# The MLP's up bias loaded early, and its first two gelus done at the end of the layer before

## What was changed

`b1_part` gets memory of its own that is there from the first layer on, and `b1` is loaded at the first layer's start, behind the output weights. In the last entry, behind `up_middle`, a new step `gelu_middle` makes gelus 0 and 1 of the first pair on ACT, in the spare buffer `pr[0]`, and rounds them into the last 256 columns of `up` (rows k = 0 and 1), which unit 14 fills later. DVE makes their low halves at the end of `split_middle`. SP loads unit 4 in the last entry (its own `begin_middle`), as soon as unit 0 is split. In the MLP the first pair skips gelus 0 and 1; ACT and DVE split unit 3 at f = 0, unit 4 at f = 1, units 5 and 6 behind gelu 2, and from then on one unit a step as before. SP starts the MLP with `b2`, and its unit loads begin with unit 5.

```diff
+        b1_part = top.enter_context(nc.sbuf_tensor("b1_part_m", [P, FC, 1], F32))
...
+        def load_b1(sp):
+            with nc.allow_non_contiguous_dma(reason="2048 bias values, one per partition and chunk"):
+                sp.dma_start(b1_part[:, :, :], b1.rearrange("(c p a) -> p c a", p=P, a=1))\
+                    .then_inc(begun["b1_loaded"], 16)
...
             do["up_middle"]()
+            do["gelu_middle"]()
...
                     load_weights(WEIGHTS["out"])
+                    load_b1(sp)
+
+                    def begin_middle():
+                        staging.load(sp, m0 + staging.SLOTS)
...
+                def gelu_middle():
+                    act.wait_ge(begun["b1_loaded"], 16)
+                    for f in range(2):
+                        act.wait_ge(begun[f"J_full{f}"], 1)
+                        nc.scalar.activation(pr[0][:, f, 0:2 * R], J[f][:, 0:2 * R], ACT.Gelu_apprx_tanh,
+                                             bias=b1_part[:, f, :]).then_inc(begun[f"J_taken{f}"], 1)
+                        act.wait_ge(begun[f"J_taken{f}"], 1)
+                        nc.scalar.activation(first_gelu(up, f)[0], pr[0][:, f, 0:2 * R], ACT.Copy)\
+                            .then_inc(begun["g_hi"], 1)
...
                 def split_middle():
                     for u in range(1, BEGUN):
                         staging.take_lo(nc, dve, m0 + u, begun_targets[m0 + u])
+                    for f in range(2):
+                        hi, lo = first_gelu(up, f)
+                        dve.wait_ge(begun["g_hi"], f + 1)
+                        nc.vector.tensor_tensor(lo, pr[0][:, f, 0:2 * R], hi.bitcast(F32), ALU.subtract)\
+                            .then_inc(begun["g_split"], 1)
...
+def first_gelu(up, f):
+
+    return [w_[:, f, FF - 2 * R:FF] for w_ in up]
...
-        EARLY = 4
+        def taken_at(f):
+            lead = BEGUN if f < LAG else BEGUN + 1
+            return [u for u in range(f + lead - (f == LAG), f + lead + 1) if u < FC]
...
             def _(sp):
-                with nc.allow_non_contiguous_dma(reason="2048 bias values, one per partition and chunk"):
-                    sp.dma_start(b1_part[:, :, :], b1.rearrange("(c p a) -> p c a", p=P, a=1))\
-                        .then_inc(consts_loaded, 16)
                 sp.dma_start(b2_all[:, :], b2.partition_broadcast(P)).then_inc(consts_loaded, 16)
...
-                for u in range(staging.first[1], staging.first[2]):
-                    if u not in staging.prefetched(1):
-                        staging.load(sp, u)
-                    if u == staging.prefetched(1)[-1] + 2:
+                for u in range(u0 + staging.SLOTS + 1, staging.first[2]):
+                    staging.load(sp, u)
+                    if u == u0 + staging.SLOTS + 1:
...
-                pool.wait_ge(consts_loaded, 32)
+                pool.wait_ge(consts_loaded, 16)
...
                 def pair(i, t, ahead, first):
-                    if first:
-                        act.wait_ge(consts_loaded, 32)
                     for f in range(FC):
                         j, n = w.use("J", 2)
                         slot = f % RING
-                        act.wait_ge(J_full[j], n + 1)
-                        nc.scalar.activation(g[slot][:, :], J[j][:, 0:PR], ACT.Gelu_apprx_tanh,
-                                             bias=b1_part[:, f, :]).then_inc(J_taken[j], 1)
-                        act.wait_ge(J_taken[j], n + 1)
-                        nc.scalar.activation(gs[slot][0][:, :], g[slot][:, :], ACT.Copy).then_inc(g_hi, 1)
-                        if first and f == 0:
-                            staging.take_hi(nc, act, u0 + BEGUN, targets[u0 + BEGUN])
-                        if first and f + EARLY < 2 * (FC // 2):
-                            staging.take_hi(nc, act, u0 + f + EARLY, targets[u0 + f + EARLY])
+                        if not first or f >= LAG:
+                            act.wait_ge(J_full[j], n + 1)
+                            nc.scalar.activation(g[slot][:, :], J[j][:, 0:PR], ACT.Gelu_apprx_tanh,
+                                                 bias=b1_part[:, f, :]).then_inc(J_taken[j], 1)
+                            act.wait_ge(J_taken[j], n + 1)
+                            nc.scalar.activation(gs[slot][0][:, :], g[slot][:, :], ACT.Copy).then_inc(g_hi, 1)
+                        if first:
+                            for u in taken_at(f):
+                                staging.take_hi(nc, act, u0 + u, targets[u0 + u])
...
+                    def gelu_part(f, h, r):
+                        t = first_gelu(up, f)[h] if first and f < LAG else gs[f % RING][h][:, :]
+                        return t[:, r * R:(r + 1) * R]
```

More of the change, by code:

```diff
@@ L223, in xattn_kernel @@
         down0 = [top.enter_context(nc.sbuf_tensor(f"down0{h}_m", [P, 2, H], F32R)) for h in HALVES]
+        b1_part = top.enter_context(nc.sbuf_tensor("b1_part_m", [P, FC, 1], F32))
         begun = {name: top.enter_context(nc.semaphore(f"{name}_m"))
-                 for name in ("n_hi", "n_split", "J_full0", "J_full1")}
-        middle = (up, nT0, down0, begun)
+                 for name in ("n_hi", "n_split", "J_full0", "J_full1", "J_taken0", "J_taken1", "g_hi", "g_split",
+                              "b1_loaded")}
+        middle = (up, nT0, down0, b1_part, begun)
+        def load_b1(sp):
+            with nc.allow_non_contiguous_dma(reason="2048 bias values, one per partition and chunk"):
+                sp.dma_start(b1_part[:, :, :], b1.rearrange("(c p a) -> p c a", p=P, a=1))\
+                    .then_inc(begun["b1_loaded"], 16)
         attention(nc, top, staging, 0, ident, handed, banks, x, ctx_rows, key_mask, q_b0,
-                  (kv_b0,), out_b0, post_w0, None, None, middle)
+                  (kv_b0,), out_b0, post_w0, None, None, middle, load_b1)
         ahead = [top.enter_context(nc.sbuf_tensor(f"{name}_1", [P, width], F32))
@@ L261 @@
        "norm", "affine", "residual", "projected", "finish", "load", "keep", "store", "handover", "begin_middle",
-       "up_middle", "split_middle")
+       "up_middle", "gelu_middle", "split_middle")
 def engine_ops(**own):
@@ L271, in attention @@
 def attention(nc, top, staging, L, ident, handed, banks, x, ctx_rows, mask, q_b, kv_b, o_b,
-              norm_w, norm_b, out, middle=None):
+              norm_w, norm_b, out, middle=None, load_b1=None):
     S, J, O, T = banks
@@ L275, in attention @@
     if L == 0:
-        up, nT0, down0, begun = middle
+        up, nT0, down0, b1_part, begun = middle
     st = ExitStack()
@@ L684, in weights @@
                                 staging.load(sp, u)
-                    all_entries(sp, w, engine_ops(weights=weights, turn=turn, query=uses_j, key=uses_j, value=uses_j,
+                    all_entries(sp, w, engine_ops(begin_middle=begin_middle, weights=weights, turn=turn, query=uses_j, key=uses_j, value=uses_j,
                                                   output=uses_j, turn_query=uses_t,
@@ L883, in begin_middle @@
                         staging.take_hi(nc, act, m0 + u, begun_targets[m0 + u])
-                all_entries(act, w, engine_ops(begin_middle=begin_middle, weights=weights, weights_of=weights_of, turn=turn, query=query, key=key, value=value,
+                def gelu_middle():
[7 more added lines that the diff above has]
+                            .then_inc(begun["g_hi"], 1)
+                all_entries(act, w, engine_ops(gelu_middle=gelu_middle, begin_middle=begin_middle, weights=weights, weights_of=weights_of, turn=turn, query=query, key=key, value=value,
                                                turn_query=turn_query, context=context, turn_context=turn_context,
@@ L1900, in mlp @@
         down_rest = [sb(f"down{h}", [P, FC - 2, H], F32R) for h in HALVES]
-        b1_part = sb("b1_part", [P, FC, 1])
         b2_all = sb("b2_all", [P, H])
@@ L1910, in mlp @@
         J_full = [begun[f"J_full{i}"] for i in range(2)]
-        J_taken = [sem(f"J_taken{i}") for i in range(2)]
+        J_taken = [begun[f"J_taken{i}"] for i in range(2)]
         A_full = [sem(f"A_full{i}") for i in range(4)]
@@ L1916, in mlp @@
         n_hi, n_split = begun["n_hi"], begun["n_split"]
-        g_hi, g_split = map(sem, ("g_hi", "g_split"))
+        g_hi, g_split = begun["g_hi"], begun["g_split"]
         PER_PAIR = dict(J=FC, g=FC, pair=1, n=1)
@@ L2047, in pair @@
                         slot = f % RING
-                        dve.wait_ge(g_hi, w.event("g"))
-                        nc.vector.tensor_tensor(gs[slot][1][:, :], g[slot][:, :], gs[slot][0][:, :].bitcast(F32),
-                                                ALU.subtract).then_inc(g_split, 1)
-                        if first and f == 0:
-                            staging.take_lo(nc, dve, u0 + BEGUN, targets[u0 + BEGUN])
-                        if first and f + EARLY < 2 * (FC // 2):
-                            staging.take_lo(nc, dve, u0 + f + EARLY, targets[u0 + f + EARLY])
```

(10 more changed lines are left out.)

## The program it belongs to

```
out = rmsnorm(attn_out, postnorm_w)
out = gelu(out @ mlp_w1 + mlp_b1) @ mlp_w2 + mlp_b2
return out + residual
```

## Where the time went without the edit

| | us |
|---|---|
| median of 3 runs | 1147.17 |
| lowest and highest of them | 1145.53, 1148.09 |
| the profiled execution, its own time | 1147.63 |
| its span, first to last instruction | 1145.6 |
| PE busy | 1078.2 (94%) |
| DVE busy | 694.2 (61%) |
| ACT busy | 647.9 (57%) |
| POOL busy | 315.7 (28%) |
| mean granted TensorE clock | 0.981 of full speed |

### Its profile

The page is one execution under the profiler, slowest core; times in us unless marked ns, Lnnn a source line. Parts: engine busy times, 40 slices in busy tenths (PEclk is TensorE's granted clock), DMA queues, the critical chain, the costliest instruction groups (busy, mean ns, idle before and its releaser), DMA issues. The chain is left out here.

```text
span 1145.6 us, 27381 instructions
## 1 busy us (share of the span) xinstructions
PE 1078.2 (94%) x8976; PEld 914.1 (80%) x8976; DVE 694.2 (61%) x2690; ACT 647.9 (57%) x2204; POOL 315.7 (28%) x493
## 2 busy tenths in 40 slices
PE   5899999999999998499999999999988999999995
PEld 4788888888888887499999999998966787787773
DVE  4577777777777776572122122112236999999995
ACT  4445555555555554473333333333427999999994
POOL 1223333333333333100000000000001455555564
PEclk9899999999999999899999999999988999999999
DMA  8211111111111110185011010010211112211200
GB/s 289 77 40 49 50 49 50 60 59 58 56 53 48 48 46 10 50 276 154 1 56 55 0 55 36 18 55 1 74 37 59 47 65 80 78 48 69 78 22 29
DMA packets 65356, 71.16 MB, mean 62 GB/s; under 512 B 7057, under 2 KB 41105, under 8 KB 65297
## 3 DMA queue, kind: packets, MB, share of 16 engines
q1 hardware_dynamic: 65296, 70.42, 19.2%
HBM read 49.43 MB, written 20.97 MB: 61 GB/s over the span
## 5 line engine op out<-in xcount | busy, mean ns | idle before, releaser
L747 POOL TENSOR_TENSOR pr<-pr,rec 128x512 f32<-128x512 f32 x128 | 130.5, 1041 | 296.2 <-DVE rec L1019 296.2
L1568 ACT ACTIVATE staged<-staged,nmax 128x128 f32<-128x128 f32 x512 | 198.2, 397 | 1.5 <-DVE nmax L1656 1.5
L2018 ACT ACTIVATE g_m<-J,b_part_m 128x256 f32<-128x256 f32 x128 | 60.5, 473 | 217.6 <-PE J L175 213.2
L852 ACT ACTIVATE pr<-pr,nmax 128x256 f32<-128x256 f32 x256 | 126.7, 501 | 3.2 <-DVE nmax L1008 3.1
L1656 DVE CUSTOM_DVE_ANT_0 staged<-S,madd 128x128 f32<-128x128 f32 x512 | 114.1, 283 | 1.8 <-issue 1.7
L1999 POOL TENSOR_TENSOR resid_m<-resid_m,b_all_m 128x512 f32<-128x512 f32 x16 | 21.8, 1385 | 321.0 <-DMA resid_m<-in_x 321.0
L1568 ACT ACTIVATION_READ_ACCUMULATOR staged<-staged,nmax 128x1 f32 x512 | 100.6, 196 | 0.0
L175 PE MATMUL J<-uplo,uphi 128*128 128x256 f32 x768 | 99.8, 286 | 0.1
L175 PE MATMUL J<-uplo 128*128 128x512 f32 x384 | 97.4, 404 | 0.0
L1008 DVE CUSTOM_DVE_ANT_0 pr<-S,madd 128x256 f32<-128x256 f32 x256 | 92.5, 418 | 7.7 <-PE S L1214 7.6
L175 PEld LDWEIGHTS J<-uplo,uphi 128*128 128x128 f32 x768 | 93.9, 191 | 3.4 <-issue 2.8
(11 more groups left out here) (242 smaller groups left out, 2835.9 us busy)
## 6 DMA issues: line engine op xcount, KB each, us to landing
kept_c<-uplo SPq DMA_DIRECT2D x32, 256.0 KB, 2.8
staged<-in_L_xattn_mlp_w SPq DMA_DIRECT2D x16, 512.0 KB, 4.8
rows<-in_ctx SPq DMA_DIRECT2D x16, 256.0 KB, 2.8
rows<-in_x SPq DMA_DIRECT2D x16, 256.0 KB, 3.0
kept_n<-n_out SPq DMA_DIRECT2D x16, 256.0 KB, 2.3
n_in<-kept_n SPq DMA_DIRECT2D x16, 256.0 KB, 3.8
resid_m<-in_x SPq DMA_DIRECT2D x16, 256.0 KB, 2.9
kept_y<-y_out_m SPq DMA_DIRECT2D x16, 256.0 KB, 2.1
```

The source lines that it names most:

```text
L747: pool.tensor_tensor(part, part, by.unsqueeze(2).broadcast_to([P, per_bank, keys]), ALU.mult).then_inc(normed, 1)
L852: last = nc.scalar.activation(part, part, ACT.Exp, bias=nmax[slot][:, at], scale=-1.0, accum_out=den[slot][:, at])
L1568: last = nc.scalar.activation(pr[k][:, i, :], pr[k][:, i, :], ACT.Exp, bias=nmax[k][:, i:i + 1], scale=-1.0, accum_out=den[r][:, at:at + 1])
L2018: nc.scalar.activation(g[slot][:, :], J[j][:, 0:PR], ACT.Gelu_apprx_tanh, bias=b1_part[:, f, :]).then_inc(J_taken[j], 1)
```

## Expected

TensorE bounds nearly everywhere, except its 8.16 us hole at the MLP's start. PE's start 481.6 + 8.49 + 1.76 = 491.9; unit 6's hold puts up 5 at 492.6, not 497.37: 4.8 us less, 1142.5 us, range 1140.3 to 1145.6.

## On the chip

Faster: a run takes 0.53% less time than it did.

The changed kernel takes 1140.57 us in the median of 15 runs (1138.04 to 1142.66), the kernel before 1147.03 in as many (1142.06 to 1149.59). The ratio is 0.9947, with a 95% interval of 0.9936 to 0.9958: faster by 6.5 us, 1.9 us under the forecast of 1142.5 and inside its range. The profiled execution took 1140.77 us (span 1138.8, mean granted clock 0.984), against 1147.63 before (1145.6 and 0.981), so the two traces stand 6.86 us apart. One execution each of two kernels further down (1525.01 us of r1_alloc_only, 2659.27 us of r4_units_first) ran in a slower state; it counts in their medians and not in their ratios.

The account below looks back on a forecast made before the run.

Parts of the forecast that it names:

- The gelus on ACT: Last entry: table load, two gelus and copies, 3.08 us, fit ACT's free 3.62 us; n_out not moved, cost nothing.
- The two subtractions: First layer's end on DVE: all engines pass 0.8 us later; SP issues at 481.54, PE starts at 481.6, hole 2.6 us.
- PE's first steps: MLP start, up 2 to down 2: 8.49 us plus the clock's share, PE ready for up 5 at 491.9.
- the clock's term: Half clock behind PE's new start adds 1.76 us to its first three steps; bounds nothing or 1.76.
- Unit 6: Next late load at the MLP's start: lands at 491.1 (490.7 to 493.1), holds PE 0.7 us, up 5 at 492.6.
- b1's term: SP's queue at the MLP's start: b1's removal brings unit 6's landing forward 2.0 us, bounds nothing to 2.4.
- the rule of the Trainium skill: A DMA takes 2.0 us plus bytes at 436 GB/s: unit 6 in at 488.9, PE not held.
- The seam's gain: Between first layer and MLP: up 5 starts at 492.6 instead of 497.37, 4.8 us less; bounds 2.7 to 5.1.
- what the MLP's start gains is passed on whole: Rest of the MLP, 530 to 845 us: PE is busy throughout and nothing later waits for anything but PE.
- b1 at the first layer's start: Full queue at 13 us: forecast no cost; rival, a 9.2 us issue possible, hT delayed, over 1149.5 us, chance 0.03.
- No hold: Rival: gelu 3 done before PE comes to up 5; gain 5.5 us, or 7.2 with the clock up; chance 0.22.
- Unit 6 late, and the clock with it: Rival: unit 6 lands at 493.1 or later, PE stands 2.8 us, clock costs 1.76; gain 0.9 us, chance 0.13.

Follow-up runs that it names:

- r1_alloc_only: The kernel before with only b1_part's memory allocated early, as in the change, b1 still loaded and used where it was; 1143.89 us, ratio 0.9980.
- r4_units_first: The changed kernel with units 5 and 6 ahead of b2 and the residual rows on SP's queue; 1137.26 us, ratio to the kernel before 0.9919.
- s6: The changed kernel with gelus 0 and 1 put back into the MLP, b1 and unit 4 still early; 1140.73 us, ratio to the kernel before 0.9952.
- s7: The changed kernel with unit 4 loaded in the MLP again, ahead of unit 5; 1141.41 us, ratio to the kernel before 0.9957.
- s9: The kernel of s8 with two up product sets whose result nothing uses added on PE around the seam; 1131.9 us, ratio to the kernel before 0.9890.
- s5: The kernel before with b1 in memory of its own and loaded early, nothing else of the change; 1145.61 us, ratio 0.9988.
- r2: The changed kernel with 64 unused bytes ahead of the tile `down` and 64 behind it; 1139.52 us, ratio to the kernel before 0.9931.
- r3: The changed kernel with b1's memory allocated ahead of `nT0` instead of behind `down0`; 1137.0 us, ratio to the kernel before 0.9915.
- s10: The changed kernel with the same unused products as s9 and nothing else; 1142.04 us, ratio to the kernel before 0.9957.
- s8: The changed kernel with b1's memory ahead of `nT0`, and units 5 to 8 first on SP's queue; 1135.84 us, ratio to the kernel before 0.9905.

## Review

### Why the prediction was right, and where it wasn't

**The gelus on ACT: right.** 1.28 us of table load and the two gelus with their copies lie in the hole, from 475.34 to 478.37, and n_out did not move. That they were worth nothing that shows at up 5 (s6) was not forecast, though the prediction's own terms set the gain by unit 6 and not by PE's start.

**The two subtractions: right.** SP's first issue came at 481.30 (481.54 forecast), PE at 481.50 (481.6), its hole is 2.65 us (2.6).

**PE's first steps: the clock's term was too small.** Step by step PE would have started up 5 at 489.88 + 2.83 = 492.71, not at 491.9. The step "another 1.76 us, the only row of a start at this clock" took the clock's share from a start that had 3.7 us of half clock behind it; here it was 5.9 us, and the first two steps took 5.26 and 3.12 us, 2.72 over the 2.83 each. In s6 PE started 1.06 us later than in the change and the clock came back at the same T + 9.2; in s7, with PE's start where the change has it, it came back at T + 6.1. So it isn't PE's start alone that sets when the clock comes back, and what does stays open. s9 shows that this term came from PE's standing ahead of the MLP: with work there it is zero.

**Unit 6: the mechanism right, b1's term too large.** PE was held for gelu 3 behind unit 6 by 0.71 us in the list of waits and 493.58 - 492.71 = 0.87 from start to start, where 0.7 was forecast, and r4 took it away by the order of the queue alone. But both ends of that hold lie 0.8 to 1.0 us later than forecast: unit 6 was in at 492.11, not 491.1. From b2's issue to it 10.81 us passed (492.11 - 481.30), where 9.52 were forecast; of the 2.15 us less than before, unit 4 takes the 1.44 worked out (1.50 in s7), so b1's removal was worth 0.7, not 2.0, and s5 measures it by itself at 0.8. It lay inside the bounds of 0 and 2.4, and I chose the wrong end. By the rule of the Trainium skill that the prediction quoted ("DMA: Bandwidth & Descriptors", "Anatomy of one DMA") unit 6 would have been in at 488.9 and PE not held; it was in 3.2 us later.

**The seam's gain** was therefore 3.7 us (T + 19.04 to T + 15.36), not 4.8.

**What the prediction did not have** is the 1.92 us in the four pairs on `nT1`. It took the MLP behind up 5 as unchanged ("what the MLP's start gains is passed on whole"), and b1's memory of its own has no term in its sum. r1 shows the term by itself, r2 and r3 that it follows the addresses. A seam of 3.7 and an address of 1.9 gave a total near the forecast: the sum was nearer than its terms. That is luck. The measured time lies 0.27 us above the range's lower end; its middle terms, the clock and b1, both missed by 1 us or more, and the gain that made up for them was not forecast.

**The rivals.** b1 at the first layer's start did what its rival feared of the queue: the two kept_c issues took 9.50 us, where the rival had bounded one at 9.2. But the issues ended at 24.26, not at 27.0, and hT came at 34.45. They ended 6.45 us later than before, where the rival had 9.2, and that was covered. "No hold" did not happen in the change; r4 shows its worth, 4.55 us at up 5 (T + 19.04 to T + 14.49) instead of 5.5, as the clock's term was too small. "Unit 6 late, and the clock with it" did not happen in the change either, but s10 shows its mechanism whole: a stand of 3.53 us, then half clock, 1.7 us lost.

**The second attention's 1.28 us** are the clock of the two executions and not the change. All kernels but the one before have that attention's memory where the change has it, and its length (span less MLP's end) goes with the time at half clock in it, counted without the last stretch, which reaches the end: 296.0 us with 6.8 us (r4), 297.5 to 298.0 with 13.7 (the change, r1, r3, s7, s9), 299.3 to 299.4 with 17.1 (the kernel before, s5, s6, s8), 300.5 to 300.6 with 20.5 (r2, s10).

**What stays open:** which rule of the addresses sets the products' pace, and what sets when the clock comes back behind the seam.

### What to carry to other kernels

When a stall is removed, ask for two things behind it: which transfer is late next, and at which clock the engine restarts; here each of the two limits hid what the other would have given back: the order alone paid 0.6 to 0.9 us at up 5 (r4), the clock alone nothing (s10), both together 3.3 (s9 against r3). A few products that nothing uses, put where TensorE would stand, can be worth more than the work they cost, but only if nothing else holds it behind them. And a change that moves memory is two changes: run the allocation alone, as in r1, before crediting the rest.

### What the runs showed of the hardware that was not expected

The start-to-start interval of the same products, at a granted clock of 1.00 and without waits, depends on where the tiles lie in memory. Averaged over one pair (178 intervals of 256 columns, 82 of 512), up and down products followed each other every 117.7 and 233.5 ns in pair 4, which reads `nT1`, before, 117.8 and 228.9 after the change, 114.4 and 231.8 in r2. In pair 5, which reads `nT0`, it was 118.2 and 233.7 before, 119.6 and 231.4 after the change, which cancels out to the same 45.16 us, and 117.8 and 228.3 in r3. Between the slowest and the fastest of these lie 2.4% (down) and 4.5% (up). From the change to r3 the down products of pair 5 became faster, though from step 2 on they read `down` and the gelu buffers, which did not move: it isn't a product's own operands alone that count.

The Trainium skill ("TensorE: Matmul & The Clock Gate", section "Back-to-back issue gap") gives the isolated interval as a function of the columns alone; by its formula 256 and 512 columns are an estimated 109.2 and 215.8 ns. The trace has 5 to 10% more, and a dependence on the address that the section doesn't have.

The clock can fall after PE has resumed its work. In s5 products restarted at 490.12 behind a stand of 1.75 us, and the clock went to 0.50 at 491.5; in s10 they restarted at 493.97 behind 3.53 us, and it went at 494.8. After the stands of 0.71 us in the change and of 1.23 us in s9 it stayed at 1.00.

The other surprise is b1's 2048 separate values. At the first layer's start, in a full queue, the two issues behind them took 9.50 us instead of 4.60. At the MLP's start their absence brought the landing of unit 6 forward by 0.7 to 0.8 us only: the same load was dear for the next issue in one place and cheap for the landing behind it in the other.
